# Fusion transformer on eight cores: the second group's sum over scan states by accumulating transposes

### Which function is being tuned?

```python
h = patch_embedding(x) + pos; h = concat([h, txt], axis=1)       # 32 samples, L = 141 tokens, 192 channels
h = h + mamba_ffn(layernorm(h)); h = h + attention_mlp_moe(layernorm(h))

def selective_scan(z, W_xproj, W_dt, b_dt, A_log, D_skip):        # z: 384 channels
    dt_in, Bm, Cm = split(z @ W_xproj.T)                          # 96, 16 and 16 wide: 16 states
    dt = softplus(dt_in @ W_dt.T + b_dt)
    A_bar = exp(dt[..., None] * A)
    Bx = (dt * z)[..., None] * Bm[:, :, None, :]
    h = scan over the tokens of  h_l = A_bar_l * h_(l-1) + Bx_l
    y = einsum('blds,bls->bld', h, Cm) + D_skip * z               # <- the sum over states s
    return y                                                      # then residual + y @ W_out.T
```

### What does the change do?

For group A all stays. For group B each state's product with C, still channels x tokens, is loaded as weights in six blocks (three of channels, two samples) of 128 tokens and transposed against the identity, all states adding up in the same PSUM places as tokens x channels; the last 13 tokens of both samples (78 columns) are added by an identity product as before, in the free columns of one of the two banks. After the last state ACT copies the two sums of 384 columns to SBUF (in `dt[1]`), six transposes turn them back into the two PSUM banks that held `bx`, and DVE's three additions to `acc` read those; the third block reads the 13 tokens directly. The new unit `yt` stands behind the last `sum_s` in PE's list and ahead of `S2` in ACT's.

```diff
-"A.S B.sum_s A.S A.v B.sum_s A.mt A.S*2 B.sum_s A.pl A.S B.sum_s A.S2*2 A.S B.wout A.S2 A.mt B.wout A.S2 "   # PE
+"A.S B.sum_s A.S A.v B.sum_s A.mt A.S*2 B.sum_s A.pl A.S B.sum_s B.yt A.S2*2 A.S B.wout A.S2 A.mt B.wout A.S2 "
-"A.qp A.qk A.v A.qk*5 A.qp A.qk B.dec A.qk*5 A.v B.dec A.v A.mt A.S2*2 A.w1 A.S2 A.mt A.S2 A.ctx A.S2*4 "    # ACT
+"A.qp A.qk A.v A.qk*5 A.qp A.qk B.dec A.qk*5 A.v B.dec A.v A.mt B.yt*2 A.S2*2 A.w1 A.S2 A.mt A.S2 A.ctx A.S2*4 "
...
+                elif kind == "sum_s" and g:
+
+                    j = S * g + k
+                    pe.wait_ge(s_hc.sem, j + 1)
+                    h = ring[:, j % NRING, :].rearrange("p (a l) -> p a l", l=LP)
+                    for b in range(GB):
+                        for m in range(MD):
+                            mm(P[:, bank + b, 128 * m:128 * m + 128], h[:, GB * m + b, 1:129], ident[:, :],
+                               start=(k == 0 and m == 0), stop=(k == S - 1), is_transpose=True, skip_group_check=True)
+                    l0, n = BLOCKS[-1]
+                    mm(P[:, bank, MD * 128:MD * 128 + MD * GB * n], ident[:, :], h[:, :, 1 + l0:1 + l0 + n], start=False,
+                       stop=(k == S - 1), skip_group_check=True).then_inc(s_add.sem, 1)
+                elif kind == "yt":
+                    for b in range(GB):
+                        pe.wait_ge(s_yt.sem, b + 1)
+                        for m in range(MD):
+                            at_col = 256 * m + 128 * b
+                            last = nc.tensor.transpose(P[:, bank + at_col // 512, at_col % 512:at_col % 512 + 128],
+                                                       y_tok[:, b, 128 * m:128 * m + 128], ident[:, :])
+                        last.then_inc(s_yb.sem, 1)
...
+                elif kind == "yt":                                              # ACT
+                    act.wait_ge(s_add.sem, s_add.at(g))
+                    A(y_tok[:, k, :], P[:, PLACES["sum_s", g, 0][0] + k, 0:MD * 128], ACT.Copy).then_inc(s_yt.sem, 1)
...
-                    for t, (l0, n) in enumerate(BLOCKS):                        # DVE, unit y
+                    bank = PLACES["sum_s", g, 0][0]
+                    for t, (l0, n) in enumerate(BLOCKS if g else []):
+                        if t == NT - 1:
+                            y = P[:, bank, MD * 128:MD * 128 + MD * GB * n].rearrange("p (m b l) -> p m b l", m=MD, b=GB)
+                        else:
+                            dve.wait_ge(s_yb.sem, GB)
+                            back = P[:, BXB:BXB + 2, :].rearrange("p k n -> p (k n)")[:, 0:MD * 256]
+                            y = back.rearrange("p (m b l) -> p m b l", m=MD, b=GB)[:, :, :, l0:l0 + n]
+                        v = acc[g][:, :, GB * l0:GB * (l0 + n)].rearrange("p m (b l) -> p m b l", b=GB)
+                        T.tensor_tensor(v, v, y, ALU.add).then_inc(e_y.sem, 1)
+                    for t, (l0, n) in enumerate([] if g else BLOCKS):
```

More of the change, by code:

```diff
@@ L103, in in_order @@
     return units
-BANKS = {"conv": 1, "tr": 2, "z": 2, "xp": 1, "dt": 1, "sum_s": 2, "wout": 1, "gu": 2, "dn": 1, "qp": 1, "qk": 1, "v": 1,
+BANKS = {"conv": 1, "tr": 2, "z": 2, "xp": 1, "dt": 1, "sum_s": 2, "yt": 2, "wout": 1, "gu": 2, "dn": 1, "qp": 1, "qk": 1, "v": 1,
          "S": 2, "mt": 1, "pl": 2, "S2": 2, "ctx": 1, "sum": 1, "ow": 1, "m1": 1, "m2": 1, "gate": 1, "cbt": 1, "b2": 1,
@@ L122, in next @@
             return self.sums[g], []
+        if kind == "yt":
+            return BXB, [self.tenant[BXB]]
         ring = kind in ("sum_s", "gate", "cbt", "b2", "e1", "eo") or (kind == "tr" and k == 4)
@@ L133, in take @@
         if kind == "sum_s" and k:
+            return bank, before
+        if kind == "yt":
+            self.tenant[bank:bank + 2] = [("y", g, 0)] * 2
             return bank, before
@@ L317, in early_fusion_program @@
         bc = [bc_ew[:, k, :] for k in range(NBC // 2)] + [bc_own[:, k, :] for k in range(NBC // 2)]
+        y_tok = cut(dt[1][:, :, :].rearrange("p m n -> p (m n)"), 0, GB, MD * 128)
         early = pT[:, :, :].rearrange("p a l -> p (a l)")
@@ L368, in early_fusion_program @@
         s_add, e_y = signal("y_added", S), signal("y_evac", len(BLOCKS))
+        s_yt, s_yb = signal("y_token_rows_out", 0), signal("y_turned_back", 0)
         s_wo, e_wo, s_x1 = signal("wout_done", NT), signal("wout_evac", NT), signal("x1_again", 1)
```

### What does the profiler show before the change?

How to read it: one execution, slowest core, us unless ns; L and a number is a source line. 1 busy time by engine, 2 the same in 40 slices (tenths; PEclk the granted TensorE clock), 3 DMA queues, 4 the chain that set the end, 5 groups by cost and what they waited for, 6 DMA issues and landing times.

```text
span 350.5 us, 4895 instructions; the slowest of 8 cores (344.1 to 350.5 us)
## 1 busy us (share of the span) xinstructions
PE 299.2 (85%) x1770; PEld 220.4 (63%) x1770; DVE 225.5 (64%) x394; ACT 180.6 (52%) x359; POOL 84.0 (24%) x71
## 2 busy tenths in 40 slices
PE   2694397653789989998899997999999999999996
PEld 2562264221346745556568674878778888789996
DVE  2545989999899999996753335871671053645651
ACT  1128456882557857415430637458843317764840
POOL 0170446653655855340201102000002020000000
PEclk9999589997899999999679999699999999888888
DMA  7912579631323260400000000011322000024200
GB/s 196 285 72 82 210 210 140 230 112 40 96 66 95 74 187 6 157 2 0 2 0 0 1 2 2 0 36 55 97 65 67 2 0 1 5 86 158 62 33 25
DMA packets 11587, 25.93 MB, mean 74 GB/s; under 512 B 1896, under 2 KB 4116, under 8 KB 11564
## 3 DMA queue, kind: packets, MB, share of 16 engines
q1 hardware_dynamic: 11352, 25.51, 25.9%
q10 hardware_dynamic: 212, 0.12, 0.1%
HBM read 25.12 MB, written 0.51 MB: 73 GB/s over the span
## 4 chain that ended last, share of the span: by engine, by line
PE 63%; DVE 22%; DMA 4%; issue 4%; ACT 3%; POOL 2%; SPq 1%; DVEq 0%; ACTq 0%; POOLq 0%
PE P L552 14%; DVE ring L1208 10%; PE P L622 6%; PE P L560 6%; PE P L561 5%; DVE P L1199 5%; PE P L768 3%; PE P L793 3%; PE P L792 3%; PE P L791 2%; DMA pT<-in_patches 2%; PE P L769 2%; PE P L770 2%; PE P L772 2%; PE P L771 2%
## 5 line engine op out<-in xcount | busy, mean ns | idle before, releaser
L622 PE MATMUL P<-ring,ident 128*128 128x462 f32 (+1 forms) x128 | 56.2, 569 | 22.7 <-POOL ring L1345 22.7
L1208 DVE TENSOR_TENSOR_SCAN ring<-abar,P 128x852 f32<-128x852 f32 x32 | 61.7, 1927 | 2.0 <-issue 1.2
L622 PEld LDWEIGHTS P<-ring,ident 128*128 128x128 f32 x128 | 23.6, 199 | 44.6 <-POOL ring L1345 31.3
L801 ACT ACTIVATE abar<-dt,negA 128x282 f32<-128x282 f32 x96 | 43.0, 520 | 10.1 <-DVE ring L1208 9.9
L801 ACT ACTIVATE ge<-P,vec 128x282 f32<-128x282 f32 x48 | 23.5, 498 | 41.1 <-PE P L772 40.9
L1345 POOL TENSOR_TENSOR ring<-ring,bc_early 128x846 f32<-128x846 f32 x16 | 29.3, 1829 | 31.8 <-DVE P L1199 31.8
L1345 POOL TENSOR_TENSOR ring<-ring,bc 128x846 f32<-128x846 f32 x16 | 29.3, 1834 | 28.5 <-DVE P L1199 26.4
L801 ACT ACT_TABLE_LOAD x19 | 24.4, 1283 | 8.2 <-DVE cxT L1277 4.6
L1320 POOL TENSOR_TENSOR sm<-sm,half 128x6 f32<-128x6 f32 (+1 forms) x8 | 9.5, 1187 | 70.6 <-DVE sm L1006 32.0
L552 PE MATMUL P<-ew,ge 128*128 128x192 f32 (+1 forms) x144 | 25.9, 331 | 0.0
L552 PEld LDWEIGHTS P<-ew,ge 128*128 128x128 f32 (+1 forms) x144 | 20.5, 162 | 3.9 <-issue 1.2
(11 more groups left out here) (198 smaller groups left out, 669.5 us busy)
## 6 DMA issues: line engine op xcount, KB each, us to landing
ew<-in_ew SPq DMA_DIRECT2D x6, 768.0 KB, 5.5
bc_early<-state_rows SPq DMA_DIRECT2D x16, 282.0 KB, 4.2
bc<-state_rows SPq DMA_DIRECT2D x16, 282.0 KB, 4.6
ew<-in_ew SPq DMA_DIRECT2D x6, 576.0 KB, 5.3
w_mw<-in_mw SPq DMA_DIRECT2D x1, 768.0 KB
pT<-in_cw SPq DMA_DIRECT2D x2, 288.0 KB, 3.7
w_mw<-in_mw SPq DMA_DIRECT2D x1, 576.0 KB
w_wgf<-in_wgf SPq DMA_DIRECT2D x1, 512.0 KB, 6.8
```

What stands on the lines that cost most here:

```text
L622: last = mm(P[:, bank + i, 0:MD * GB * (cols.stop - cols.start)], ident[:, :], h[:, :, cols], start=(k == 0), stop=(k == S - 1))
L801: return nc.scalar.activation(out_, in_, func, **kw)
L1208: T.tensor_tensor_scan(ring[:, j % NRING, :], abar[:, j % NABAR, :], bx_in_psum(), 0.0, ALU.mult, ALU.add).then_inc(s_h.sem, 1)
```

### What were the times without the change?

| | before |
|---|---|
| median of 3 runs | 350.06 us |
| the profiled execution: its own time / span of the slowest core | 352.31 us / 350.5 us |
| spans of the 8 cores | 344.1 to 350.5 us |
| granted TensorE clock, by core | 0.925 to 0.95 |
| busy PE / DVE / ACT / POOL | 299.2 / 225.5 / 180.6 / 84.0 us |
| L622, the sums over states of both groups | 128 instructions, 56.2 us |
| L1208, the scans / L1199, B times input | 61.7 us / 33.6 us |
| chain that ended last: PE / DVE / ACT / POOL | 63% / 22% / 3% / 2% |

### What was predicted before the run?

DVE was taken to bound group B's scan, with PE nearly balanced: 350.1 - 0.3 saved + 0.9 added at the scan's end = 350.7 us. Predicted was 350.8 us, 8 times in 10 between 348.3 and 353.5.

### Did it help?

Run time went up by 1.6%.

The changed kernel takes 355.64 us, the median of 4 runs (355.48 to 362.34), against 350.29 us before (four runs, 349.25 to 350.61). Without the run of 362.34 us, in which the cores of one die had a lower clock than the others, it is 1.0156 times the time before, with a 95% interval of 1.0129 to 1.0184. It is 5.35 us slower where 350.8 us had been forecast.

The account below looks back on a forecast made before the run.

Parts of the forecast that it names:

- A state's sum falls from 1.64 us to 0.9 to 1.0 us.: Group B's scan on PE: one state's sum, 1.64 us before, takes 0.9 to 1.0 us, about 0.7 us saved.
- Of 11 us saved at most 0.5 us arrives, because DVE has no slack.: Group B's scan: of 11 us PE time saved, at most about 0.5 arrives; DVE has 0.17 us idle in ten.
- The copies and the turning back put 0.5 to 1 us on the path; the sum takes 0.9.: End of B's scan: copies and transposes delay A's scores and all behind by 0.5 to 1 us; 0.9 is summed.
- Lower clocks are possible and skew the range upwards.: Group B's scan: PE's busy share falls to some three quarters, so granted clock may drop; no size given.
- The strongest way to the other side, PE holding the chain and half of the savings arriving.: From 136 to 157 us, seven sums: PE, not DVE, holds the chain; half of 5 us arrives, giving 348.3 us.

### Why was the prediction wrong?

The main cause of the 5.35 us: beside group B's scan TensorE had its full clock, and once the change took some of its work away it did not keep it. Its granted clock from 100 to 160 us went from 0.97 to 1.00 down to 0.86 to 0.89 on all eight cores, in stretches at 1.2 GHz instead of 2.4, and the longest lay on the critical end of the sum and what follows it (0.50 from 160 to 170 us on core 7). Cutting the old identity products from 846 to 510 columns, with no transpose in the sums, did the same: clock 0.87 to 0.90 and 357.41 us, 1.022 times the time before. Filling the saved time of the changed kernel with matmuls of no use brought the clock back to 0.97 to 1.00 and the middle of the eight spans in the profiled execution from 351.6 to 347.5 us. Over all executions, by the median span of the faster die in each, it was from 350.4 to 347.5 us, with 345.5 before the change: some 3 of 5 us are the clock, and some 2 us remain at full clock.

Point by point:

- *A state's sum falls from 1.64 us to 0.9 to 1.0 us.* Right, at full clock. In core 7's timeline after, the next unit's first weight load starts 0.99 us after the state's first:

```profile
150.14 0.64 PEld L630 LDWEIGHTS P<-ident,ring 128*128 128x128 f32 x6
150.14 0.88 PE L630 MATMUL P<-ident,ring 128*128 128x128 f32 x6
...
151.13 0.27 PEld L707 LDWEIGHTS P<-kr,qr 64*70 64x70 f32 x6
```

- *Of 11 us saved at most 0.5 us arrives, because DVE has no slack.* The saving indeed did not arrive, but the step took DVE's time as given. The results of A's feed-forward products reach DVE through ACT, and at half clock one of these products, two instructions, takes 1.02 us instead of 0.48: DVE was busy for 8.12 us of the ten from 110 to 120, before for 9.62. The slack was also read from ten microseconds alone, where DVE was idle for 0.17 us; from 100 to 160 us it was idle for 3.0 us of 60 on the same core. No run saved TensorE time and kept the full clock, so how much of a saving would arrive there is not shown. The stage came out 1.55 us later on core 0 at its last product, a loss that had no term in the sum (core 0 had started the scans 0.7 us earlier, so from first scan to last product it lost about 2.3 us).
- *The copies and the turning back put 0.5 to 1 us on the path; the sum takes 0.9.* At full clock, right in size for the wait itself: from the last product to DVE's additions it was 2.11 us before and 3.06 us in the changed kernel with matmuls as filling, 0.95 us more. In the changed kernel itself it was 5.30 us, since the sum, the turning back and the scores ahead of them ran at half speed; it cost 3.2 us instead of 0.9. With the turn back alone, the old sums kept, it was 3.70 us at full clock, 1.6 us more than before. What was missing even at full clock lies behind the wait: on core 0, with matmuls as filling, the first reciprocals behind attention came 1.0 us later than before the change, but the span ended 2.5 us later (347.0 against 344.5), after a clock of 0.95 from 200 to 300 us where it had been 0.97. No run was made on these last 1.5 us.
- *Lower clocks are possible and skew the range upwards.* This is the step that failed, by its size. The mechanism was named, from a row in which 8.61 us of 10 were followed by less and then by a clock of 0.52, but it had no term in the sum, which gave 350.7 us, and the range left 2.7 us above the forecast for it and everything else. By the runs the clock is worth about 3 to 4 us here: 4.1 us between the change without and with matmuls as filling in the two profiled executions, 2.9 us over all of them. With the accumulating transposes and no turn back, where the clock fell for longer, the loss was 5.8 us (351.4 against 345.6). The 355.64 us lie above the range's 353.5.
- *The strongest way to the other side, PE holding the chain and half of the savings arriving.* Nothing of the kind was seen: even with no turn back the kernel took 355.69 us. That was at the lower clock; at full clock it was not tried.

In the two profiled executions a second thing hides part of the loss: the slowest core's span grew by 3.2 us, the middle one by 6.0. Before, two cores ran at 0.82 from 300 to 340 us in the profiled execution and ended at 350.0 and 350.5 us, when the six others ended at 344.1 to 346.6. After, no core was under 0.99 there, and all ended at 350.3 to 353.7. Whether the lighter load beside the scan has to do with that was not tried; the stretch fell on other pairs of cores in three of the other five kernels, and on none in two.

The Trainium skill, in "TensorE: Matmul & The Clock Gate", Part 1, says that "the default state is throttled, and activity releases the throttle". This case agrees: the filling with matmuls raised the clock of core 0 from 0.87 to 1.00 over 100 to 160 us. The same page, in Part 4 on the PE-mode transpose, says that the full clock does not engage for transposes, which do not count as busy time in the same way. Here they did: six more transposes per state held the clock at 0.97 to 1.00 in that stretch on all cores of the profiled execution, as matmuls of the same length did, so the measurement decides against it for this kernel. What stays open is why on two of the eight cores of that execution the clock fell to 0.50 all the same behind the scan, from 160 to 172 us. TensorE waits for the copies there with either filling, and with matmuls as filling no core of the one profiled execution fell so.

### What carries over to other kernels?

Before taking work off TensorE in a stage that another engine bounds, look at what granted clock the stage has and whether the work is what keeps it: a kernel with 336 of 846 columns per state simply left out became 2.2% slower. Price the half-speed case from the rows (the same product at both clocks, 0.48 and 1.02 us here) and put it into the sum with a probability, above all where the critical path goes through TensorE next. And read all the cores, since the slowest one can be slow for another reason and hide or feign a part of the effect.

### What did the runs show of the hardware that was not expected?

- Accumulating 128 x 128 float32 transposes in PSUM over 16 states runs at 0.99 us a state for six and a 78-column product, against 1.64 us for the identity product of 846 columns. In the trace such a transpose is one instruction, while a float32 matmul is two (six transposes are x6, the single 78-column product is x2, and a state's old sum, two matmuls, is x4).
- From 100 to 160 us the granted clock went with how much TensorE had to do and not with the kind of work. On core 0 it was 1.00 in the kernel before (busy for 54.59 us), with matmuls as filling (54.56) and with transposes as filling (55.40); it was 0.87 in the changed kernel (49.25) and 0.89 with fewer columns and no transpose in the sums (50.31).
- A stretch at 0.81 to 0.84 from 300 to 340 us falls on one pair of neighbouring cores in some executions (in four of the seven profiled ones: 6 and 7, 2 and 3 twice, 4 and 5), while the six other cores have 1.00 there. In the kernel before the pair took 350.0 and 350.5 us against 344.1 to 346.6 of the others, with the turn back alone 352.7 and 353.7 against 346.4 to 350.6.
